# Bucket lookups by a one-sided mask over row steps, in slots of their own, in an audio tower kernel

## What was changed

The one-hot of a partition is `row start before the query` and `next row's start not before it`: two passes over 128 x 2944. The change keeps only the first, a mask of all partitions that start before the query. TensorE multiplies it not with the samples of a partition but with the difference of its samples from those of the partition before, so that the sum over the mask is the last such partition's samples; the differences are made by one product with a matrix of steps. The masks have two buffers. The transfer that shifted row starts by a partition falls away. Lookups 6 and 7 are moved ahead of the places and the lane numbers; plan and slots of the search change, and three more unread products are issued in every second iteration of the search.

```diff
@@ plan
         QUOTA = [1, 1, 1, 1, 1, 1, 1, 0, 0, 1, 1, 1, 1, 0, 0, 1]
+        SEARCH_QUOTA = [1, 0, 0, 0, 0, 1, 1, 0, 0, 1, 1, 1, 1, 0, 0, 1]
+        SEARCH_SLOTS = (0, 5, 6, 9, 11, 12, 15)
...
-        PHASES += [("sorted", 0), ("l", 7), ("gap", 3), ("l", 1), ("v", 2)]
+        PHASES += [("sorted", 0), ("l", 4), ("s", 1), ("l", 5), ("v", 2)]
...
             for k in ks:
-                phases += [("v", 3), ("gap", 1)]
                 for g in range(len(GROUPS)):
                     phases += [("s", 1), ("l", 3)]
...
-        PHASES += pick(range(4)) + [("v", 4)] + POST + pick((4,)) + POST + pick((5,)) + POST + [("gap", 6)] + POST
+        PHASES += pick(range(4)) + [("v", 4)]
+        for k in range(4, 8):
+            PHASES += POST + pick((k,))
         PHASES += [("l", 1), ("gap", 4), ("l", 12), ("s", 1), ("l", 8), ("v", 1)]
-        PHASES += pick((6, 7)) + [("gap", 64)] + 4 * POST + [("l", 1), ("gap", (LAST - FIRST) * STEPS), ("v", 1)]
+        PHASES += [("gap", 32)] + 4 * POST + [("l", 1), ("gap", (LAST - FIRST) * STEPS), ("v", 1)]
...
+                    quota = QUOTA if sorted_in is None else SEARCH_QUOTA
                     if kind in "vl":
-                        room = 3 * QUOTA[at % STEPS] if at >= 8 * STEPS else 3
+                        room = 3 * quota[at % STEPS] if at >= 8 * STEPS else 3
...
                         at, used = at + 1, 9 if kind != "gap" else 0
+                        while kind == "s" and at % STEPS not in SEARCH_SLOTS:
+                            at += 1
@@ SyncE
-            sp.wait_ge(s_rowd, 1)
-            sp.dma_start(rowd[0:P - 1, 1:2], rowd[1:P, 0:1]).then_inc(s_rown, 16)
@@ GpSimd
+            pool.affine_select(out=row_steps, in_=ident[:, :], compare_op=ALU.not_equal, fill=-1.0,
+                               base=1, pattern=[[-1, P]], channel_multiplier=1).then_inc(s_query, 1)
@@ VectorE, search
+                did(dve.tensor_copy(smp_f, smp_i[:, 0, :]))
...
+                dve.wait_ge(s_diff, 1)
+                link(dve.tensor_copy(smp_i[:, 0, :], bank[7][:, 0:NS]))
...
-                def row_ends(k):
-                    did(dve.tensor_scalar(below[:, :], queries[:, :], row8[:, 1, k:k + 1], None, ALU.is_le))
+                def rows_behind(k):
+
+                    if k >= 2:
+                        dve.wait_ge(s_sp, (k - 1) * len(GROUPS))
+                    dve.tensor_scalar(behind[k % 2], queries[:, :], row8[:, k:k + 1], None, ALU.is_gt)\
+                       .then_inc(s_oh, 1)
                     yield
                     yield
...
                 def pick(k):
                     r, pc = k // 4, k % 4
-                    if k:
-                        dve.wait_ge(s_sp, k * len(GROUPS))
-                    me.last()
-                    dve.scalar_tensor_tensor(out=onehot[:, :], in0=queries[:, :], scalar=row8[:, 0, k:k + 1],
-                                             in1=below[:, :], op0=ALU.is_gt, op1=ALU.mult).then_inc(s_oh, 1)
-                    yield
-                    yield
-                    yield
...
                         if g == 1 and k < 7:
-                            dve.wait_ge(s_oh, k + 1)
-                            yield from row_ends(k + 1)
+                            yield from rows_behind(k + 1)
...
-                yield from post(0)
-                yield from pick(4)
-                yield from post(1)
-                yield from pick(5)
-                yield from post(2)
-                yield from post(3)
+                for k in range(4):
+                    yield from post(k)
+                    yield from pick(k + 4)
...
-                for k in (6, 7):
-                    yield from pick(k)
                 for k in range(4, 8):
                     yield from post(k)
@@ TensorE
+                mm(bank[7][:, 0:NS], row_steps, smp_f, start=True, stop=True).then_inc(s_diff, 1)
+                yield
...
-                            mm(to, onehot[:, b * P:(b + 1) * P], smpH[:, :], start=True, stop=False)
-                            last = mm(to, onehot[:, b * P:(b + 1) * P], smpL[:, :], start=False, stop=True)
+                            mm(to, behind[k % 2][:, b * P:(b + 1) * P], smpH[:, :], start=True, stop=False)
+                            last = mm(to, behind[k % 2][:, b * P:(b + 1) * P], smpL[:, :], start=False, stop=True)
...
-                for k in range(6):
+                for k in range(8):
                     yield from pick(k)
...
                     if steps and j < 10:
-                        fill((not more) + (3 if j == 8 and (i < 9 or i % 8 == 0) else 0), i)
+                        fill((not more) + (3 if j == 8 and (i < 9 or i % 8 == 0 or i > SORTED_IN and i % 2) else 0), i)
```

More of the change, by code:

```diff
@@ L123, in audio_tower_program @@
         raw_q = AREA[:, 3 * RL:4 * RL].bitcast(i32)
-        onehot = in_area(PN * P // 2).bitcast(bf16)
-        below = in_area(PN * P // 2).bitcast(bf16)
+        behind = [in_area(PN * P // 2).bitcast(bf16) for _ in range(2)]
         queries = in_area(PN * P)
@@ L128, in audio_tower_program @@
         win = wins.rearrange("p (k n w) -> p k n w", k=4, w=WIN)
+        row_steps = wins[:, 0:P]
+        smp_f = wins[:, P:P + NS]
         cmp_w = in_area(PN * WIN).rearrange("p (n w) -> p n w", w=WIN)
@@ L182, in audio_tower_program @@
         smpL = sb("samples_low", [P, NS + 1], bf16)
-        rowd = sb("rowd", [P, 2])
-        row8 = sb("row8", [P, 2, 8])
+        rowd = sb("rowd", [P, 1])
+        row8 = sb("row8", [P, 8])
         counted = sb("counted", [P, PN])
@@ L311, in audio_tower_program @@
         s_rowd = sem("row_starts_ready")
-        s_rown = sem("row_starts_shifted")
-        s_oh = sem("onehot_ready")
+        s_diff = sem("row_steps_ready")
+        s_oh = sem("rows_ahead_marked")
         s_sp = sem("samples_picked")
@@ L940, in sort_and_search @@
                 yield
+                dve.wait_ge(s_query, 2)
+                did(dve.tensor_copy(smp_f, smp_i[:, 0, :]))
+                yield
+                me.last()
+                dve.tensor_scalar(rowd[:, :], smp_i[:, 0, 0:1], first_row[:, 0:1], None, ALU.add).then_inc(s_rowd, 1)
+                yield
+                dve.wait_ge(s_rowd, 1)
+                did(dve.tensor_scalar(row8[:, :], piece_off[:, :], -1.0, rowd[:, 0:1], ALU.mult, ALU.add))
+                yield
+                dve.wait_ge(s_diff, 1)
+                link(dve.tensor_copy(smp_i[:, 0, :], bank[7][:, 0:NS]))
+                yield
                 did(dve.tensor_scalar(smp_i[:, 1, :], smp_i[:, 0, :], 0x7F80, None, ALU.bitwise_and))
                 yield
-                did(dve.tensor_scalar(smp_i[:, 2, :], smp_i[:, 0, :], 0x7F, None, ALU.bitwise_and))
-                yield
-                did(dve.memset(rowd[:, 1:2], 1e6))
-                me.last()
-                dve.tensor_scalar(rowd[:, 0:1], smp_i[:, 0, 0:1], first_row[:, 0:1], None, ALU.add).then_inc(s_rowd, 1)
+                link(dve.tensor_scalar(smp_i[:, 2, :], smp_i[:, 0, :], 0x7F, None, ALU.bitwise_and))
                 yield
@@ L952, in sort_and_search @@
                 yield
-                dve.wait_ge(s_rowd, 1)
-                did(dve.tensor_scalar(row8[:, 0, :], piece_off[:, :], -1.0, rowd[:, 0:1], ALU.mult, ALU.add))
-                yield
-                dve.wait_ge(s_rown, 16)
-                did(dve.tensor_scalar(row8[:, 1, :], piece_off[:, :], -1.0, rowd[:, 1:2], ALU.mult, ALU.add))
-                yield
-                me.last()
-                dve.wait_ge(s_query, 1)
-                def row_ends(k):
-                    did(dve.tensor_scalar(below[:, :], queries[:, :], row8[:, 1, k:k + 1], None, ALU.is_le))
+                me.last()
+                def rows_behind(k):
[3 more added lines that the diff above has]
+                       .then_inc(s_oh, 1)
                     yield
                     yield
-                yield from row_ends(0)
+                yield from rows_behind(0)
                 def pick(k):
                     r, pc = k // 4, k % 4
-                    if k:
-                        dve.wait_ge(s_sp, k * len(GROUPS))
-                    me.last()
-                    dve.scalar_tensor_tensor(out=onehot[:, :], in0=queries[:, :], scalar=row8[:, 0, k:k + 1],
-                                             in1=below[:, :], op0=ALU.is_gt, op1=ALU.mult).then_inc(s_oh, 1)
-                    yield
-                    yield
-                    yield
                     for g, (b0, b1_) in enumerate(GROUPS):
@@ L1245, in _ @@
             did(dve.tensor_scalar(first_row[:, :], pcol[:, :], 0.5, -1e6, ALU.is_lt, ALU.mult))
-            did(dve.tensor_scalar(smpH[:, NS:NS + 1], pcol[:, :], float(NS), None, ALU.mult))
+            did(dve.tensor_scalar(smpH[:, NS:NS + 1], pcol[:, :], 0.5, float(NS), ALU.is_gt, ALU.mult))
             did(dve.tensor_scalar(pcol_i[:, 1:2], pcol_i[:, 0:1], 4, None, ALU.logical_shift_right))
@@ L1587, in turns_and_picks @@
                 pe.wait_ge(s_te, 14 * 4)
```

(15 more changed lines are left out.)

## The program it belongs to

```python
h = conv1d(x, cos(phases) * w_real - sin(phases) * w_imag)          # (16, 735, 64), 16 taps
z = layernorm(h) @ in_W.T + in_b                                    # H = 128
for l in range(2):                                                  # two recurrent layers
    bx, dx = z @ B_W[l].T + B_b[l], z @ D_W[l].T + D_b[l]
    hs = scan(lambda s, b: tanh(s @ A_W[l].T + b), bx over 735 steps)
    z = layernorm_l(z + hs @ C_W[l].T + C_b[l] + dx)
h = h + z @ out_W.T + out_b
x = layernorm(h)                                                    # 11760 nodes of 64
g = (x @ W_gat).reshape(M, 4, 4)                                    # graph attention, 4 heads
e = leaky_relu(a_src[src] + a_dst[dst], 0.2)                        # 262144 edges + self loops
alpha = softmax of e over the edges of each dst
agg = segment_sum(g[src] * alpha, dst) + b_gat
w = softmax of the two best of 4 expert scores from layernorm(agg)
h = h + sum over experts of w[e] * (gelu(x @ W1[e] + b1[e]) @ W2[e] + b2[e])
```

## Baseline

| what | value |
|---|---|
| time, median of 3 | 2953.68 us (2939.33 to 2958.94) |
| profiled execution, its own time | 2952.84 us |
| its span | 2951.1 us |
| PE busy | 1905.9 us (65%) |
| DVE busy | 1503.9 us (51%) |
| ACT busy | 824.7 us (28%) |
| POOL busy | 1859.6 us (63%) |

### Profiler output for the unedited kernel

The page is one execution under the profiler, slowest core; times in us unless marked ns, Lnnn a source line. Parts: engine busy times, 40 slices in busy tenths (PEclk is TensorE's granted clock), DMA queues, the critical chain, the costliest instruction groups (busy, mean ns, idle before and its releaser), DMA issues.

```text
span 2951.1 us, 31463 instructions
## 1 busy us (share of the span) xinstructions
PE 1905.9 (65%) x8060; PEld 1409.4 (48%) x8060; DVE 1503.9 (51%) x4252; ACT 824.7 (28%) x2506; POOL 1859.6 (63%) x1820
## 2 busy tenths in 40 slices
PE   1589999999999999994777777777777300000000
PEld 1467777777777777772545445454554200000000
DVE  7997777777546433434333333333333333333387
ACT  0134555555323324321233333323233100000000
POOL 1775545554565247315777777777777777777783
PEclk8689999999768759665555555555555555555555
DMA  5180000000000000001111111111111111111421
GB/s 135 77 340 1 2 2 2 2 2 31 10 11 10 7 9 6 2 3 20 33 30 33 29 35 29 33 30 33 33 30 34 26 19 19 19 19 19 150 69 23
DMA packets 123487, 104.52 MB, mean 35 GB/s; under 512 B 72996, under 2 KB 111999, under 8 KB 118143
## 3 DMA queue, kind: packets, MB, share of 16 engines
q1 hardware_dynamic: 70047, 72.80, 7.6%
q0 software_dynamic: 46288, 16.47, 6.6%
q10 hardware_dynamic: 7056, 14.02, 1.4%
HBM read 41.52 MB, written 61.57 MB: 35 GB/s over the span
## 4 chain that ended last, share of the span: by engine, by line
PE 35%; POOL 26%; DVE 17%; issue 14%; DMA 7%; ACT 1%; POOLq 0%; DVEq 0%; ACTq 0%; SPq 0%
POOL gathered L684 20%; PE bank L1631 10%; DMA gathered<-node_rows,ix_st 6%; PE bank L1718 6%; POOL ends L694 4%; PE bank L1704 4%; PE bank L1685 3%; DVE keys_a L892 3%; DVE keys_b L892 3%; PE bank L1624 2%; POOL gathered L680 2%; PE bank L1663 1%; PE bank L1644 1%; PE bank L1746 1%; PE bank L1584 1%
## 5 line engine op out<-in xcount | busy, mean ns | idle before, releaser
L684 POOL DMA_INDIRECT gathered<-node_rows,ix_st x938 | 909.8, 970 | 300.3 <-issue 276.3
L729 ACT ACTIVATE ring<-bank,cols 128x16 f32<-128x16 f32 x1472 | 371.2, 273 | 676.8 <-PE bank L1631 649.5
L1631 PEld LDWEIGHTS bank<-ring,params 128*128 128x128 f32 x2940 | 499.3, 221 | 126.6 <-ACT ring L729 56.3
L1631 PE MATMUL bank<-ring,params 128*128 128x16 f32 x2940 | 468.2, 272 | 2.2 <-ACT ring L729 2.2
L1361 DVE TENSOR_TENSOR sc_e<-gathered,fil 128x32 f32<-128x32 f32 x134 | 29.2, 218 | 812.7 <-DMA gathered<-node_rows,ix_st 812.7
L650 POOL DMA_INDIRECT area<-keys,line x184 | 201.4, 1095 | 193.6 <-DVE line L1003 139.9
L1806 PE MATMUL bank<-XT,params 128*128 x368 | 217.4, 694 | 159.4 <-ACT area L804 159.4
L1718 PE MATMUL bank<-XT,wr 128*128 128x256 f32 x736 | 276.4, 478 | 33.0 <-DVE ring L1270 28.2
L1820 PE MATMUL bank<-ident,lane_mg 128*128 128x128 f32 x8 | 2.1, 441 | 429.7 <-DVE lane_mg L1404 429.7
L1811 PE MATMUL bank<-params,area 128*128 128x64 f32 x736 | 253.2, 448 | 29.5 <-ACT area L804 29.5
L616 POOL TENSOR_TENSOR ring<-ring 128x256 f32<-128x256 f32 x87 | 86.6, 995 | 278.7 <-DVE ring L1272 274.1
(11 more groups left out here) (382 smaller groups left out, 3417.5 us busy)
## 6 DMA issues: line engine op xcount, KB each, us to landing
states<-lane_src SPq DMA_DIRECT2D x24, 1024.0 KB, 25.3
gathered<-node_rows,ix_st POOLq DMA_INDIRECT x1072, 2.4
states<-dump SPq DMA_DIRECT2D x136, 96.0 KB
experts_out<-area ACTq DMA_DIRECT2D x47, 256.0 KB, 2.0
XT<-experts_out SPq DMA_DIRECT2D x3, 2944.0 KB, 10.4
starts<-lane_src SPq DMA_DIRECT2D x4, 1024.0 KB, 7.1
area<-keys,line POOLq DMA_INDIRECT x184, 2.3
area<-experts_out SPq DMA_DIRECT2D x1, 2944.0 KB, 23.9
```

Of the source, the lines that this page charges most:

```text
L684: pool.indirect_dma_start(G[:, k, u, :], None, table, bass.IndirectOffsetOnAxis(ap=ix_st[:, k, u:u + 1], axis=0))\
L729: act.activation(hs[l][:, c % 3, j * B:(j + 1) * B], bank[STEP_BANK[l][c % 2]][:, j * B:(j + 1) * B], ACT.Tanh, bias=cols[:, B_B + l:B_B + ...
L1631: mm(bank[STEP_BANK[l][c % 2]][:, j * B:(j + 1) * B], aw[:, l, :], before_, start=False, stop=True, skip_group_check=True)\
```

## On the chip

Change in run time: -4.5%.

| what | before | after |
|---|---|---|
| time, median | 2948.69 us (4 runs, 2939.33 to 2958.94) | 2817.02 us (4 runs, 2806.16 to 2820.09) |
| ratio | | 0.9546, 95% interval 0.9502 to 0.959 |
| profiled execution, its own time | 2952.84 us | 2815.61 us |
| its span | 2951.1 us | 2813.9 us |
| PE / DVE / ACT / POOL busy | 1905.9 / 1503.9 / 824.7 / 1859.6 us | 1800.2 / 1484.6 / 818.4 / 1835.4 us |

A forecast was written before the change was run, and what follows sets the result against it. TensorE was taken to pace the kernel until the gathers of edge rows: 107 us of clock regained less 14 us of products gives 93 us, 2953.68 - 93 = 2861 us, 8 times in 10 between 2800 and 2930.

The forecast's parts named there:

- TensorE bounds the kernel until the gathers of edge rows begin: Up to the gathers, TensorE's two recurrences of 46 chunks set the pace; the gathers and all behind stay untouched.
- Sixteen iterations with the search take 134 us more than with the sort: Search iterations after about 728 us: eights of 224.8 and 249.9 us against 170.2, from the clock at 0.66.
- 80% of the 134 us comes back, 107 us: In the sixteen search iterations, most gaps ahead of the low clock go, returning 107 of 134 us.
- The added products cost 1.4 us an iteration, 14 us in all: Three more pairs of unread products every second search iteration: 6 x 0.23 = 1.4 us, 14 us in ten.
- The guess that the clock comes back within such products: At 879.52 us eight unread products took 2.81 us, 1.82 at full clock, so the clock seemed to return within them.
- The one-hot pass and VectorE's reads of the bank make the gaps: Lookups' first products waited 21.2 us in all, for the 3.28 us one-hot pass and VectorE's reads of the bank.
- The tail of the recurrence may gain some more: The end of the recurrence might save further time; no size given.
- The way to the other side: Scatters of starts end after the recurrence, clock still falls; products and 20 us waiting give about 2985 us; slower 0.05.

## Review

### Why the prediction was right, and where it was off

The main cause of the outcome: the search made TensorE wait for VectorE for a few microseconds at a time, and behind these waits its granted clock stood at 0.50 (1.2 GHz) for 13 to 70 us in a stage where it is the pacing engine. The change took the waits away, and the clock stayed at 1.00 (2.4 GHz) until about 1069 us. From 728 to 1060 us it was 0.72 before and 1.00 after. In three traces (the kernel before, the same with three more unread products in every second iteration, and the changed kernel with its search in the old slots) all 21 waits of lookups of 1.68 to 4.58 us were followed by a fall to 0.50. Three waits of 1.2 to 1.3 us put into the changed kernel by hand, with no more work for TensorE, brought the drops back at once: they cost 8.0, 7.9 and 9.2 us in the trace, and the kernel took 2836.8 us in place of 2817.0 us.

- *TensorE bounds the kernel until the gathers of edge rows begin, and all behind them is untouched.* Right. The last chunk's rows came 129.2 us earlier (1355.5 to 1226.3 us). The span behind them went from 1595.6 to 1587.6 us, which is no more than scatter: in five other kernels with the same work there, some of them with the old lookups, it was 1587.2 to 1594.3 us.
- *Sixteen iterations with the search take 134 us more than with the sort, and that is the clock.* Right in the main. The two eights are 224.7 and 250.1 us in the trace (the forecast had 224.8 and 249.9, with the same sum). Over just these 474.8 us the granted clock was 0.78 and then 0.70, which is 49 + 75 = 124 us of clock lost. TensorE also waited 23 us there. The two overlap in part, as the clock is low in part of the waits too, so they do not add up to the 134 us.
- *80% of the 134 us comes back, 107 us.* This is the term that was mis-sized. With the added products left out, the sixteen iterations took 335.6 us where they had taken 474.8: 139 us came back, and 134.0 us by the last rows. A fifth was held back for drops that would stay, but the changed kernel has no wait of the lookups' products left. Of the 44 us between the 2861 us forecast and the 2817 us measured this is 27. The next point is 9, and the shorter span behind the last rows, which is luck, 8.
- *The added products cost 1.4 us an iteration, 14 us in all.* Near in price (7.8 us in the six such iterations up to 40, so 1.3 us each), too high in sum: 4.8 us by the last rows, as the tail gave 3 us back. That is between one execution of each; the medians do not tell the two kernels apart. The guess that the clock comes back within such products fits as well: added to the kernel before alone they gave 39 us (2902.3 us against 2941.5). But this is a use that the changed kernel no longer has: without them it took 2808.7 us, 0.9550 of the kernel before, where with them the ratio was 0.9546. As a part of the change they brought nothing.
- *The one-hot pass and VectorE's reads of the bank make the gaps.* Right as a list, without weights. With all of the change but the old slots the kernel took 2872.1 us (last rows 60.9 us later than with it); with all of it but the old one-hot 2836.0 us (24.6 us later); the new slots alone brought the last rows 97.5 of the 129.2 us. The slots are the larger part: with them no lookup's product waited, even with the old one-hot. The parts do not add up, since a wait behind either finds the clock down already.
- *The tail of the recurrence may gain some more.* It did not: iterations 40 to 47 took 183.7 us, before 182.8.
- *The way to the other side: places are known only after the eighth lookup, so the scatters of starts end behind the recurrence, and the kernel takes 2985 us* (its terms, 14 and 20 us on 2953.68, give 2988). It did not happen. GpSimd issues the scatters behind the window gathers of all eight lookups, and not as soon as the places are known: places came later, at 1024.1 us for 998.2, but the last window gather began at 1045.4 us where it had been 1117.9, as lookups 6 and 7 were moved ahead, and the first scatter at 1046.7 us for 1119.2. The last scatters waited for the last rows, before and after. With the new slots alone, and those two lookups left behind the lane numbers, the scatters did end late: the gathers began 34 us behind the last rows, and the kernel took 2864.0 us.

The Trainium skill, in "TensorE: Matmul & The Clock Gate", Part 1, says that the throttled clock is the default state and activity releases it, and that there are two levels; the traces agree, every longer stretch from 720 to 1130 us standing at 0.50 or 1.00. Its section "HAM oscillation — how this bites in real kernels" tells of a kernel whose products wait for data in each tile of its loop and run slow behind every wait, and advises to lay out the loop so that TensorE is not left waiting. That is this kernel's case, with VectorE's reads in place of transfers: 131 us here.

Still open: which short waits take the clock down, and for how long. Two waits of 1.31 and 1.49 us were not followed by a fall, though three of 1.22 to 1.33 us made by hand were. A wait of 1.11 us, where the one-hot pass had held up the root steps, was followed by some 48 us at half clock with the added products and by some 64 us without them, one of 1.27 us made by hand by some 14 us. No run was made for that.

### What to carry to other kernels

Where TensorE paces a stage, look in the granted clock for stretches at half and then in its timeline for the last wait ahead of each; a wait of one or two microseconds in an otherwise full stream can cost several times its length (here 8 to 9 us for 1.2 to 1.3). When side work shares an in-order engine with the main chain, put each hand-over in slots where that engine has nothing long to do first, and move what other engines need (here the last lookups) ahead before thinning the slots out. Unread products are a remedy only while the waits are there; try the kernel without them once the waits are gone.

### What the runs showed of the hardware that was not expected

- An idle of 1.2 to 1.3 us put by hand into a stream that is else full took the clock from 1.00 to 0.50, three times of three, and so did one of 1.11 us in two kernels. But one of 1.31 us (up to 994.79 us in the kernel before) and one of 1.49 us (up to 978.07 us, with the added products alone) were not followed by a fall. Nor were the nine of 0.42 to 0.78 us in the traces of the kernel before, with the products alone and with the old slots.
- The clock also falls with no row of waiting: in the changed kernel at about 1070 us, behind the last product of the convolution (1052 us), where small products of the recurrences follow each other, here twelve of 16 columns each in 2.67 us:

```profile
1068.45 0.68 PE L1703 MATMUL bank<-ring,select 128*128 128x256 f32 x2
1068.97 2.67 PE L1630 MATMUL bank<-ring,params 128*128 128x16 f32 x12
1071.47 1.20 PE L1730 MATMUL bank<-ring,outw 128*128 128x256 f32 x2
```

The products on both sides are of 256 columns, 0.68 us for two ahead and 1.20 us behind. The profile counts the 2.67 us as busy, though ScalarE's tanhs lie between these products: products that each wait for the tanh of the one before look like a full engine there.
